# Patch stage: the order of row moves, texts, odd scales and low weight pieces

**Profile.** One profiled execution on the slowest core, in us unless ns is written; L12 is line 12 of the kernel. 1 busy time (PEld: TensorE's weight loads), 2 busy tenths in 40 slices (PEclk: granted clock), 3 DMA queues, 4 the chain that ended last, 5 costly groups with the idle time before them and its releaser, 6 DMA issues.

```text
span 676.6 us, 16683 instructions
## 1 busy us (share of the span) xinstructions
PE 653.5 (97%) x6464; PEld 621.5 (92%) x6464; DVE 503.9 (74%) x1160; ACT 310.9 (46%) x686; POOL 245.9 (36%) x332
## 2 busy tenths in 40 slices
PE   8889999999999999999999999999999999999994
PEld 6778899899999999989999989999999999999994
DVE  5968877888888889889786987774847484757561
ACT  4564554545445455454554456443525252525330
POOL 8873110220410302203023345654544545454513
PEclk9999999999999999999999999999999999999998
DMA  8841000000000000000000132744444335343202
GB/s 271 257 108 38 2 2 19 2 19 18 20 19 1 20 19 19 17 3 20 19 8 14 63 122 61 200 125 111 102 85 116 82 103 99 98 94 94 31 9 23
DMA packets 33550, 42.83 MB, mean 63 GB/s; under 512 B 7607, under 2 KB 27097, under 8 KB 33487
## 3 DMA queue, kind: packets, MB, share of 16 engines
q1 hardware_dynamic: 20031, 27.72, 13.2%
q0 software_dynamic: 11280, 11.59, 9.6%
q10 hardware_dynamic: 2176, 2.64, 1.3%
HBM read 32.77 MB, written 10.25 MB: 64 GB/s over the span
## 4 chain that ended last, share of the span: by engine, by line
PE 72%; DVE 15%; issue 3%; SPq 3%; DMA 2%; ACT 2%; POOL 1%; POOLq 0%; DVEq 0%
PE pair L1741 12%; PE pair L1742 11%; PE pair L1743 11%; PE lone L1741 7%; PE lone L1742 7%; PE lone L1743 7%; PE ct_ps L1865 4%; PE pair L1855 4%; PE vt_ps L1842 3%; SPq L507 2%; DVE vals L1277 2%; DVE zsum L1267 2%; PE lone L2070 2%; DVE top L1258 2%; DVE expo L1261 1%
## 5 line engine op out<-in xcount | busy, mean ns | idle before, releaser
L904 POOL DMA_INDIRECT out<-yrow,held x48 | 74.8, 1559 | 97.4 <-DVE yrow L1693 89.1
L1141 ACT ACTIVATE act_f<-pair 128x384 f32<-128x384 f32 (+1 forms) x120 | 48.7, 455 | 73.0 <-PE pair L1743 73.0
L1741 PE MATMUL pair<-xe_hi,fc_hi 128*128 128x384 f32 (+1 forms) x256 | 82.0, 320 | 0.0
L1742 PE MATMUL pair<-xe_lo,fc_hi 128*128 128x384 f32 (+1 forms) x256 | 81.7, 319 | 0.0
L1743 PE MATMUL pair<-xe_hi,fc_lo 128*128 128x384 f32 (+1 forms) x256 | 81.6, 319 | 0.0
L974 ACT ACTIVATE expo<-expo 69x552 f32<-69x552 f32 x64 | 42.5, 664 | 59.8 <-DVE expo L1261 59.0
L960 ACT ACTIVATE qkv<-pair,bq_sb 128x276 f32<-128x276 f32 x97 | 47.1, 486 | 33.1 <-PE pair L1743 32.6
L960 ACT ACTIVATE qkv<-lone,bq_sb 128x276 f32<-128x276 f32 x95 | 46.0, 485 | 33.7 <-PE lone L1743 33.5
L1741 PE MATMUL pair<-xT_hi,wq_hi 128*128 128x276 f32 x194 | 59.8, 308 | 0.0
L1741 PE MATMUL lone<-xT_hi,wq_hi 128*128 128x276 f32 x190 | 58.4, 308 | 0.4 <-DVE z_row L1203 0.4
L885 POOL DMA_INDIRECT held<-token_rows,found_ix x45 | 50.5, 1121 | 21.5 <-issue 12.4
(11 more groups left out here) (304 smaller groups left out, 1972.6 us busy)
## 6 DMA issues: line engine op xcount, KB each, us to landing
raw_fc<-c_fc SPq DMA_DIRECT2D x8, 1024.0 KB, 5.8
raw_pj<-c_proj SPq DMA_DIRECT2D x8, 1024.0 KB, 6.0
raw<-w_qkv SPq DMA_DIRECT2D x6, 512.0 KB, 10.7
out<-h SPq DMA_DIRECT2D x8, 276.0 KB
token_rows<-sent POOLq DMA_DIRECT2D x7, 285.7 KB, 7.2
raw<-patches SPq DMA_DIRECT2D x3, 384.0 KB, 5.2
raw<-patches ACTq DMA_DIRECT2D x3, 384.0 KB, 7.1
raw<-w_l ACTq DMA_DIRECT2D x1, 1024.0 KB, 7.1
```

What stands on the lines that cost most here:

```text
L904: pool.indirect_dma_start(out, bass.IndirectOffsetOnAxis(ap=xg[p][0:n, t, D:D + 1].bitcast(U32), axis=0), yrow[p][0:n, t, :], None, bounds ...
L1141: gelu = act.activation(act_f[f % 2][:, a:b], pair[f % 2][:, h, 0:b - a], ACT.Gelu)
L1741: pe.matmul(dst, l_hi, r_hi, start=(first and n == 0), stop=False)
L1742: pe.matmul(dst, l_hi, r_lo, start=False, stop=False)
```

**Old kernel.**

| what | value |
|---|---|
| time, median of 3 runs | 679.56 us (677.28 to 682.56) |
| the profiled execution | 678.52 us, span 676.6 us |
| busy: PE, DVE, ACT, POOL | 653.5 (97%), 503.9 (74%), 310.9 (46%), 245.9 us (36%) |
| mean granted TensorE clock | 0.996 |
| patch stage | up to about 47 us of the span |
| PE busy, 26 to 32, 32 to 38, 38 to 44 us | 4.22, 6.00, 4.36 us |
| DVE busy in the same | 5.66, 5.62, 5.65 us |
| PE busy, 56 to 62, 62 to 68, 68 to 74 us | 5.30, 5.49, 6.00 us |

**Computes.**

```python
z = _layernorm(patches, ln1_g, ln1_b)
z = jnp.einsum('bnp,pe->bne', z, W_proj) + b_proj
z = _layernorm(z, ln2_g, ln2_b)
z = jnp.concatenate([cls, z], axis=1) + pos_emb
h = jnp.concatenate([z, txt], axis=1)                 # 32 x (1 + 36 + 32) x 256
h = h + attn(_layernorm(h))                           # 16 heads of 64, softmax over axis 2
h = h + ffn(_layernorm(h))                            # 8 experts, top 2 with a capacity
```

**Modification.** SyncE issues all weight pieces first, then the row moves of all nine tiles in one series, then the texts of groups 1 to 7, then `id_parts`. GpSimd scales an odd tile in its own iteration of the patch loop, and computes its halves of the low pieces 0 and 1 in iterations 6 and 7 in place of 1 and 3; its pieces 4 and 5 come before the second group's positions. VectorE keeps piece 0 in the loop (iteration 3), and puts pieces 1 and 2 behind it. In group 0 VectorE's input normalisation of group 1 stands in units 2 and 3 in place of 0 and 1.

```diff
--- before.py
+++ after.py
@@ -535,20 +535,13 @@
             for run in TEXT_RUNS:
                 load_text(run, slice(0, 1), s_text)
             load_wq(4)
+            load_wq(5)
             move_rows(0)
-            load_wq(5)
-            move_rows(1)
-            load_text(TEXT_RUNS[0], slice(1, GROUPS), s_texts)
-            load_text(TEXT_RUNS[1], slice(1, GROUPS), s_texts)
-            move_rows(2)
-            move_rows(3)
-            move_rows(4)
-            for run in TEXT_RUNS[2:]:
+            for i in range(1, PT):
+                move_rows(i)
+            for run in TEXT_RUNS:
                 load_text(run, slice(1, GROUPS), s_texts)
-            for i in range(5, PT - 1):
-                move_rows(i)
             sp.dma_start(parts_of[:, :, :], id_parts).then_inc(s_parts, 16)
-            move_rows(PT - 1)
 
 
             out_tile = out.rearrange("(t p) d -> p t d", p=TR)
@@ -703,13 +696,13 @@
                 if i + 2 < PT:
                     root_patches(i + 2)
                 root_rows(i)
-                if i >= 2 and i % 2 == 0:
-                    scale_odd(i - 1)
-                if i in (1, 3):
-                    low_wq(i // 2)
+                if i % 2:
+                    scale_odd(i)
                 if i == 2:
                     pool.wait_ge(s_pos, 16 * (len(POS_RUNS) + len(SHIFT_RUNS)))
                     pool.tensor_tensor(pos_sb[:, :, :], pos_sb[:, :, :], pos_in[:, :, :], ALU.add).then_inc(s_summed, 1)
+                if i in (6, 7):
+                    low_wq(i - 6)
                 if i == 4:
                     pool.wait_ge(s_summed, 1)
                     pool.wait_ge(s_class, 16 * BPG)
@@ -720,10 +713,11 @@
                     root_in(Step(0), 0)
             for n in range(NOW - 1, 4):
                 low_wq(n)
+            low_wq(4)
+            low_wq(5)
             rows_here(2)
             pool.wait_ge(s_texts, 16 * len(TEXT_RUNS))
             add_positions(Step(0), 1)
-            low_wq(4)
 
 
             def root_mid(st, shift):
@@ -852,7 +846,6 @@
                 if g + 1 < GROUPS:
                     root_in(Step(g), 1)
                 if g == 0:
-                    low_wq(5)
                     rows_here(PT - 1)
                 if g + 2 < GROUPS:
                     add_positions(Step(g), 2)
@@ -1549,8 +1542,8 @@
                     low_patches(i + 1)
                 if i + 2 < PT:
                     norm_patches(i + 2)
-                if 1 <= i <= NOW:
-                    low_wq(i - 1)
+                if i == 3:
+                    low_wq(0)
                 if i == PT - 1:
                     low_xT(Step(0), 0)
                 norm_z(i)
@@ -1559,7 +1552,9 @@
                 if i == 6:
                     norm_in_end(Step(0), 0)
 
+            low_wq(1)
             take_max(Step(0), 0)
+            low_wq(2)
 
             def unit(m):
                 g, u = divmod(m, UNITS)
@@ -1588,9 +1583,9 @@
                     put_place(st, -2)
                 if u == 1 and g >= 2:
                     put_row(st, -2)
-                if u == 0 and more:
+                if u == (2 if g == 0 else 0) and more:
                     norm_in(st, 1)
-                if u == 1 and more:
+                if u == (3 if g == 0 else 1) and more:
                     norm_in_end(st, 1)
                 if m + NOW < 6:
                     low_wq(m + NOW)
```

**After the run.** Slower: a run takes 0.92% more time than it did.

| | before | changed |
|---|---|---|
| time, median of 9 runs | 682.51 us (677.28 to 684.05) | 687.51 us (685.02 to 688.55) |
| ratio, 95% interval | 1 | 1.0092 [1.0065, 1.0118] |
| the profiled execution, its span | 678.52, 676.6 us | 685.06, 683.2 us |
| first `m_stat` of group 0 (VectorE, attention stage) | 109.06 us | 115.62 us |
| from there to the end of the span | 567.5 us | 567.6 us |

The kernel became slower by 0.9% by the ratio; the quotient of the two medians is 1.0073, which its interval contains, as single times of one kernel spread over 3.5 to 7 us. The last two lines of the table place the loss in the two profiled executions: all 6.6 us of it are there at 115 us, and the rest of the program takes as long as before.

What follows compares the result with a forecast made beforehand. SyncE, VectorE and GpSimd were taken to share the limit to about 46 us, VectorE then TensorE from 57 to 80 us. VectorE's +4.5 us less TensorE's 1 us gave +3.5 us: 683 us, range 677.5 to 689.

Steps and rivals of the forecast that it cites:

- SyncE's issue as the limit: SyncE's queue: 43 moves at 0.77 us from 23.4 us put the first text at about 56.6 us.
- VectorE's wait: VectorE ahead of group 1's normalisation: idle some 6 us for its rows, then 1.5 us work, reaching 72 us.
- it can regain about 1 us: TensorE, 90 to 100% busy around VectorE's normalisation work: wins back about 1 us only of the delay.
- the +4.5 us at VectorE: End of group 1's normalisation on VectorE: 72 us where it stood at 67.3 before.
- the risk: TensorE, idle during the wait, may be granted a lower clock, at a further cost; no size given.
- The loop to end about 2 us earlier: Patch loop: low pieces taken off GpSimd and VectorE and earlier tile 1 moves end it about 2 us sooner.
- The strongest way to the other side: Text transfer without row moves in the queue: lands at 64 us, nothing waits, 677 us; no chance of its own.

Runs made afterwards that it cites:

- texts between the moves: Changed kernel with SyncE's earlier order put back, texts of groups 1 to 7 in two lots between the row moves; ratio to before 1.0016 [0.9987, 1.0044].

**Why the time rose by 0.9%, and where the prediction was right and wrong.**

The prediction was 683 us (677.5 to 689), 3.5 us over the 679.56 us then known for the kernel before, and most likely within 1% of it. Measured: 687.51 us against 682.51, ratio 1.0092 [1.0065, 1.0118], and 6.6 us between the two traces. The direction and the cause were right; the size was too small, 3.5 us against 5.0 between the medians and 6.6 between the traces, and the ratio's interval reaches past 1%.

**The main cause is the texts of groups 1 to 7, issued behind the row moves of all tiles.** SyncE issues the 48 moves at 0.79 us each, so the texts start at 56.65 us and the last lands at about 69 us. VectorE stands 6.61 us in front of group 1's normalisation, and its marks behind it come 6.6 us late. With SyncE's old order alone put back into the changed kernel the ratio fell to 1.0016 [0.9987, 1.0044] and the wait was gone; with the texts ahead of the last two tiles' moves it was 0.9993 [0.9963, 1.0024]. The old kernel with the new order alone waited 17.5 us, in its one execution.

**SyncE's issue as the limit: right.** The prediction took 43 moves at 0.77 us from 23.4 us and had the first text at 56.6 us; it was 56.65. It had the positions added by 70 to 71 us; they were, at 70.9. It drew this from three lines: the length of a series of moves, the issue of the texts, and their landing. The Trainium skill, page "DMA: Bandwidth & Descriptors", section "Anatomy of one DMA — SWDGE (gpsimd) path", says of its path that waits are made by the issuing sequencer and that the DMA engines just work off their queues. That the DMA engines themselves never wait, no run here shows. SyncE's waits within the series were short, two of 0.5 us for rows; what its queue shows is that the texts, which wait for nothing, are issued only when the 48 moves ahead of them are, at 56.65 us.

**VectorE's wait: right.** Some 6 us were forecast, 6.61 measured; its next step was forecast to stand at 72 us, where the low part of a weight piece began at 72.48 us, and at 67.27 in the kernel before.

**The step that failed: "it can regain about 1 us".** The prediction took 1 us off the +4.5 us at VectorE for slack of TensorE, and came to +3.5. In the traces nothing was regained, and more was lost. The next sum of exponentials on VectorE came 5.0 us late (68.07, now 73.08), the one behind it 6.0 us (72.39, now 78.36). The second half of the normalisation, 1.04 us, had been done ahead of that point before and now stands behind it; the prediction moved the statistics to unit 2 but forgot this half. The rest is TensorE's clock, granted at 0.50 after the standstill: with TensorE kept busy over the wait, the stretch from the statistics to the next group's transposed input took 12.54 us in place of 12.94, and 12.35 with no wait at all, so 0.4 to 0.6 us. 5.0 + 1.0 + 0.6 = 6.6 us, which is what the next groups' marks show (6.56 us). VectorE, busy 5.93 of the 6 us from 74 to 80 us, gave nothing back, however idle the engine behind it. On the clock the prediction named the risk without a size. The Trainium skill, page "TensorE: Matmul & The Clock Gate", Part 1, says that "the default state is throttled, and activity releases the throttle"; this trace agrees, with 0.50 when work came back and 1.00 some 5 us later.

**"The loop to end about 2 us earlier": right in kind, too large.** The last tile's statistics moved from 46.14 to 44.92 us, 1.2 us. VectorE's two pieces that left the loop were 0.64 and 1.09 us long, not twice 1.64. The prediction had GpSimd's two leave it too, but they only moved to its iterations 6 and 7. Beside them a small step of VectorE grew (VectorE and GpSimd in the changed kernel, then VectorE before):

```profile
45.60 1.08 DVE L1191 SCALAR_TENSOR_TENSOR z_rs<-a_var,z_mv 128x1 f32<-128x1 f32 x1
...
45.41 1.27 POOL L674 TENSOR_TENSOR wq_lo<-raw,wq_hi 128x512 fp32r<-128x512 f32 x1
...
46.82 0.16 DVE L1198 SCALAR_TENSOR_TENSOR z_rs<-a_var,z_mv 128x1 f32<-128x1 f32 x1
```

The step ended with GpSimd's piece, at 46.68 us, 0.9 us later than at its length before, and tile 8's row comes right behind it. So of the 1.2 us TensorE's first product of the next stage, which waits for that row, kept 0.3. At tile 7 the same step took 0.66 us and ended within 0.02 us of the piece in iteration 6. No run tested that the piece is what held it. With the pieces' moves alone, and all else as before, the ratio was 1.0026 [1.0004, 1.0047]: they bring no gain. The prediction's judgement that this gain can't be kept holds for the changed kernel.

**The strongest way to the other side, texts that land at 64 us: did not come.** The five texts took 12.4 us from first issue to last landing though no row move was issued among them, and the last of them took 10.23 us to land, where it had taken 9.61 us in the kernel before.

**What to carry to other kernels.**

An in-order queue of transfers is a schedule with prices: add up what the issuing engine needs for the entries ahead of a load, and compare its landing with the time at which the first consumer arrives. A load that depends on nothing should stand as late as its consumer allows and not later; here putting the texts ahead of two of the nine tiles' moves was the difference between 0.9% and nothing. When work is moved behind a wait, count every part that used to be done ahead of it.

**What the runs showed of the hardware that was not expected.**

The issue of a row move costs SyncE more than that of most texts, which are far larger. The changed kernel's moves (at most 36 KB each, all 48; shortest, median and longest in ns), beside the five texts (63 to 224 KB) in the stretch from 40 to 90 us:

```profile
L507 SPq DMA_DIRECT2D held<-z_row x48: 555/724/1198, 18.6 to 55.9; - x48
```

```profile
L532 SPq DMA_DIRECT2D held<-txt x5: 246/357/3806, 56.7 to 58.7; - x5
```

The text issues have a median of 0.36 us, the moves of 0.72; the fifth text took 3.81 us, so that the five together cost 5.89. This fifth text, of 224 KB as two others, took 3.2 to 4.2 us to issue in all eight traces, behind two other texts as well as behind four. Why is open. The end of the texts' transfer is slow too: from 65 to 68 us the DMA engines moved 24 to 25 GB/s at a share of 0.07, about one of sixteen. Which text that was, and whether the landing can be drawn forward there, wasn't tested.

The profiled executions differ by 3 to 4 us at one place: GpSimd's first gather of token rows by `found_ix`, in the stage of the experts. Its timeline row in the changed kernel, and in the one with the texts ahead of tile 8:

```profile
421.13 1.62 POOL L878 DMA_INDIRECT held<-token_rows,found_ix  x1 [3.92 <-DMA token_rows<-sent]
```

```profile
417.49 5.17 POOL L880 DMA_INDIRECT held<-token_rows,found_ix  x1 [3.98 <-DMA token_rows<-sent]
```

Four of the eight profiled executions had about 1.6 us (before, changed, texts between the moves, texts ahead of tiles 7 and 8) and 567.2 to 567.6 us from the first `m_stat` to the end; the other four had about 5.2 us and 570.2 to 571.8 us. Two single executions can differ by 0.5% for this alone; their marks ahead of it can be compared all the same. Each kernel has one trace, so that one kernel takes both lengths is likely from the spread of its times (677.28 to 684.05 us before) but not shown. The cause is open.
